# Moving value statistics into a projection, reordering two stages, and loading a convolution's input halves once: a five-stage float32 kernel on one Trainium2 core

## The chip, the core and the metric

The kernel runs on one core of one Trainium2 chip. The core has a matrix engine (PE, or TensorE), a vector engine (DVE), a scalar engine (ACT), a general engine (POOL), a queue engine (SP) that here only issues transfers, and 16 DMA engines. They run side by side and wait for each other through semaphores. The metric is the device time of one launch in microseconds (us), as a median of several runs. Everything is float32.

## The reference

The input is `x` of 32 sequences, 512 tokens, 256 channels. The output is the input plus an attention-like layer plus a feed-forward layer with 4-bit rounding, both of the normalized input. The kernel does the feed-forward layer first and keeps `x + ffn` in `acc_d`. What matters of the other layer:

```
q, k, v = silu(conv4(x @ Wq)), silu(conv4(x @ Wk)), silu(conv4(x @ Wv))     # causal, one filter per channel
delta   = chunked delta rule of q, k, v, beta                              # a scan over chunks of 32 tokens
long, short = conv64(v), conv5(v)                                          # causal, one filter per channel
head_stats(t) = per head: mean, variance, mean |t|, l2 norm; averaged over the 4 heads
gates   = softmax(mlp([x, head_stats(short), head_stats(long), head_stats(delta), head_stats(v)]))
o       = gates . (short, long, delta, v) + static * sigmoid(x @ Wres + bres) * short
og      = sigmoid(mlp([x, head_stats(o), head_stats(v)]))
attn    = rmsnorm(o * og) @ Wo
out     = x + attn + ffn                                                    # the layers read layernorm(x)
```

The statistics of `v` depend on `v` alone, so they can be taken wherever `v` is at hand.

## The kernel before

One program of six stages, each in its own block; a stage begins when all engines have left the one before.

- `constants` (0 to 109 us of the span) loads and rounds the weights. Its SP queue also writes `bands_d`, a 16 MB table of the long and short filters (L278), and zeros one column of `v_second_d` (L282, from the tile `zv`), then waits until these writes have landed.
- `ffn` (to 1317 us) is the feed-forward layer over 128 tiles. The change leaves it alone.
- `project` (to 1988 us) handles one sequence per step. PE multiplies the six 128-channel slices of q, k and v (`qkv`, L947), ACT scales by the first tap (`tap`, L871), DVE (five slices, `conv`, L797 and L799) and POOL (one) add the other three taps, ACT applies silu (L886, L889). PE transposes values and keys back to token rows (`turn`), ACT copies the values to `p_vt` (`values`), DVE scales the keys (`keys`), and PE and DVE form the chunks' products `p_gm` (`gram`, L1012 and L847). For each sequence SP issues, in this order: the load of the next input (L719), the stores of q, of `v_d`, four of `v_first_d`, four of `v_second_d` (L730), of `br_d`, of `k_d`, of `qkT_d`, and sixteen of `gram_d` (L746). Each engine's order is a list of (lag, step) pairs at the end of its function: lag 2 means that in step t the engine does this for sequence t - 2. Tiles that are stored have two buffers, so DVE's `gram` of sequence n waits until the `gram_d` stores of n - 2 have landed.
- `local_convs` (to 2360 us) computes the 64-tap and 5-tap filters as matmuls with band matrices (L1170), in 8 rounds of 512 matmuls: 64 channels times half of the sequences per round. A tile of 128 tokens needs its own tokens and the 64 before it, so the window tile `l_win` holds the values twice: part w = 1 as (first half, second half) of each tile, part w = 0 as (second half of the tile before, first half of this one). SP loads both parts from `v_first_d` and `v_second_d`, four transfers of 1 MB a round (L1070), the band matrices (4 MB for each two rounds, L1083) and stores the results (two of 2 MB a round, L1091). ACT copies the results out of PSUM in 16 pieces a round (`take`, L1150), and PE may be four pieces ahead of it. DVE inverts matrices meanwhile; POOL's queue loads and stores these, 512 KB each way per 24 us.
- `scan` (to 3023 us) is the chunked recurrence. The change only moves the place of its statistics in `moments_d`.
- `mix` (to the end) handles one sequence per step: DVE takes `bn_stats` of short, values and long (L1755), ACT their mean absolute values (L1883, `accum_out`), POOL turns them into moments, DVE into features; PE runs the two small networks (L1965, L1978, L1991, L1995, then `logit` L2002 and `gate` L2008 with 4 and 1 columns per matmul), DVE combines the four paths (L1805, L1796), and PE projects the result (`output`, L1955). The order is again a list of (lag, step) pairs per engine.

In the trace each float32 matmul of the program stands as two instructions, so `x8` in the program's order is `x16` in the trace.

## Time and profile before

| | us |
|---|---|
| median of 3 runs (3723.6 to 3733.82) | 3723.64 |
| the profiled execution | 3738.9 |
| its span | 3737.4 |

| stage | us from the span's start | PE busy | DVE busy | ACT busy | DMA share |
|---|---|---|---|---|---|
| constants | 0 to 109 | 12 | 32 | 17 | 0.97 |
| ffn | 109 to 1317 | 1159 | 1030 | 579 | 0.19 |
| project | 1317 to 1988 | 593 | 495 | 509 | 0.61 |
| local_convs | 1988 to 2360 | 301 | 270 | 133 | 0.91 |
| scan | 2360 to 3023 | 589 | 458 | 175 | 0.66 |
| mix | 3023 to 3738 | 639 | 632 | 495 | 0.57 |

Read it by rows: over a stage the engine with the largest busy time is a candidate for what bounds it, but only the waits tell. Register and DMA-issuing instructions are not counted as busy, so the SP queue has no column at all; it has to be read from its own timeline. "DMA share" is how much of the time the 16 DMA engines moved packets on average. PE's busy time depends on the clock that it was granted.

### The profile page before, as it was taken

Reading aid. Unit: us, or ns where it says so; the run is one execution under the profiler, and the core shown is the slowest. Engines: PE = TensorE matmul, PEld = TensorE weight load, DVE = VectorE, ACT = ScalarE, POOL = GpSimd, SP = SyncE. Lnnn points to the kernel's source line nnn. Section 1 sums busy time; section 2 is a strip of 40 time slices with the busy share of each in tenths; the row PEclk is TensorE's granted clock in tenths of the full one; section 3 lists DMA queues with packets and bytes.
Section 4 is the critical chain, followed back from the end, with each engine's and each line's share of the span. In section 5 each row is a group of like instructions: output and inputs, shape, how many; then the busy total and the mean of one; then the engine's idle time right before and its main releaser. Section 6 shows DMA issues by size and latency. Waiting matters only on the chain. (4 is left out here: it accounts for less than half of the span.)

```text
span 3737.4 us, 77392 instructions
## 1 busy us (share of the span) xinstructions
PE 3292.4 (88%) x23650; PEld 2334.1 (62%) x23650; DVE 2917.0 (78%) x8029; ACT 1908.1 (51%) x4369; POOL 1515.6 (41%) x2110
## 2 busy tenths in 40 slices
PE   1699999999999989999984899599999949999998
PEld 0466666666666635454444889488788835666655
DVE  3688888888888767877865995388865649999996
ACT  1344444444444468888861334122222337777775
POOL 0354544444445456666640000322322214454543
PEclk9999999999999999999986999799898968888888
DMA  9211111111111136666667998676676645656662
GB/s 220 68 56 56 56 56 57 59 57 58 56 56 56 52 107 174 179 173 175 183 172 182 308 281 242 160 165 158 154 167 158 144 141 164 200 170 193 181 183 74
DMA packets 779033, 518.58 MB, mean 139 GB/s; under 512 B 399496, under 2 KB 730400, under 8 KB 775712
## 3 DMA queue, kind: packets, MB, share of 16 engines
q1 hardware_dynamic: 764432, 484.48, 48.6%
q0 software_dynamic: 9600, 29.37, 2.3%
q8 instruction: 145, 2.38, 0.3%
q10 hardware_dynamic: 4752, 1.50, 0.2%
q14 instruction: 104, 0.85, 0.1%
HBM read 308.93 MB, written 223.02 MB: 142 GB/s over the span
## 5 line engine op out<-in xcount | busy, mean ns | idle before, releaser
L635 PE MATMUL banks<-wgu,f_xT 128*128 128x352 f32 x2048 | 642.1, 467 | 27.2 <-ACT f_xT L579 23.6
L635 PEld LDWEIGHTS banks<-wgu,f_xT 128*128 128x128 f32 x2048 | 380.0, 190 | 251.7 <-issue 59.2
L947 PE MATMUL banks<-p_xT,wqkv 128*128 128x512 f32 x768 | 374.1, 610 | 40.9 <-DVE p_y L799 28.1
L653 PE MATMUL banks<-wd,f_hT 128*128 128x256 f32 (+1 forms) x1536 | 377.5, 387 | 2.6 <-ACT f_hT L603 2.6
L1170 PE MATMUL banks<-l_win,l_band 128*64 128x64 f32 x4096 | 301.3, 335 | 73.5 <-DMA l_band<-bands_d 49.6
L1170 PEld LDWEIGHTS banks<-l_win,l_band 128*64 128x64 f32 x4096 | 299.0, 169 | 75.9 <-issue 71.4
L653 PEld LDWEIGHTS banks<-wd,f_hT 128*128 128x128 f32 (+1 forms) x1536 | 280.7, 189 | 98.7 <-issue 42.5
L797 DVE SCALAR_TENSOR_TENSOR p_y<-banks,taps,p_y 128x511 f32<-128x511 f32 x320 | 238.9, 747 | 93.7 <-ACT p_y L871 88.1
L608 ACT COPY f_dn<-banks 128x256 f32<-128x256 f32 x128 | 47.8, 374 | 511.1 <-PE banks L653 511.1
L1150 ACT COPY l_loc<-banks 128x512 f32<-128x512 f32 x128 | 133.1, 1040 | 256.4 <-PE banks L1170 256.4
L495 POOL TENSOR_TENSOR f_rs<-f_rs,nhalf 128x1 f32<-128x1 f32 x128 | 75.7, 591 | 426.1 <-DVE f_rs L529 426.1
L947 PEld LDWEIGHTS banks<-p_xT,wqkv 128*128 128x128 f32 x768 | 131.7, 191 | 173.9 <-issue 98.9
L1755 DVE BATCH_NORM_STATS2 m_bn<-m_X 128x6 f32<-128x64 f32 x1536 | 203.2, 210 | 38.1 <-DMA m_X<-delta_d 24.1
L505 POOL TENSOR_TENSOR f_hq<-f_hq,f_hs 128x704 f32<-128x704 f32 x128 | 177.5, 1386 | 113.3 <-DVE f_hq L187 113.3
L1330 POOL TENSOR_TENSOR s_solver<-s_ib,s_br 32x512 f32<-32x512 f32 x128 | 137.3, 1073 | 198.6 <-DMA s_br<-br_d 191.8
L765 POOL TENSOR_SCALAR p_part<-p_up,taps 128x511 f32<-128x511 f32 (+2 forms) x96 | 150.6, 1569 | 160.3 <-ACT p_up L875 147.1
L1458 ACT COPY s_S<-banks 64x512 f32<-64x512 f32 x120 | 69.4, 578 | 270.6 <-PE banks L1562 270.6
L1955 PE MATMUL banks<-wo,m_ofT 128*128 128x256 f32 x512 | 202.2, 580 | 1.2 <-ACT m_ofT L1891 1.2
L500 POOL TENSOR_TENSOR f_xq<-f_xq,f_xs 128x256 f32<-128x256 f32 x128 | 168.2, 1314 | 58.5 <-DVE f_xq L187 53.9
L1955 PEld LDWEIGHTS banks<-wo,m_ofT 128*128 128x128 f32 x512 | 155.5, 311 | 37.3 <-ACT m_ofT L1891 1.4
L1796 DVE SCALAR_TENSOR_TENSOR m_o<-m_X,m_pr,m_o 128x256 f32<-128x256 f32 x384 | 172.4, 509 | 3.4
L1537 PE MATMUL banks<-s_r,s_solver 128*128 128x64 f32 x1024 | 143.4, 286 | 33.4 <-DVE s_r L1367 18.9
(240 smaller groups left out, 7694.3 us busy)
## 6 DMA issues: line engine op xcount, KB each, us to landing
loc_d<-l_loc SPq DMA_DIRECT2D x16, 2048.0 KB, 13.6
s_qk<-qkT_d SPq DMA_DIRECT2D x64, 512.0 KB, 6.6
m_X<-loc_d SPq DMA_DIRECT2D x64, 512.0 KB, 6.8
bands_d<-taps_d SPq DMA_DIRECT2D x4, 4096.0 KB, 38.0
f_x<-in_hidden_states SPq DMA_DIRECT2D x128, 128.0 KB, 2.1
xnT_d<-f_xT SPq DMA_DIRECT2D x128, 128.0 KB, 1.9
f_keep<-in_hidden_states SPq DMA_DIRECT2D x128, 128.0 KB, 2.0
acc_d<-f_dn POOLq DMA_DIRECT2D x128, 128.0 KB, 2.1
```

The costliest lines, as they stand in the source:

```text
L500: g.tensor_tensor(q3, q3, bc(xs[:, b, 1, :], QB, 2), ALU.mult).then_inc(xq_ready, 1)
L505: g.tensor_tensor(q3, q3, bc(hs[:, b, 1, :], QB, 2), ALU.mult).then_inc(hq_ready, 1)
L635: ins = t.matmul(psum[2 + 2 * m + half][:, 0:GH], xT[:, b, 2 + k, :], c["wgu"][:, k, at:at + GH], start=k == 0, stop=k == 1)
L653: ins = t.matmul(psum[1][:, 0:D], hT[0:w, b, k, :], c["wd"][0:w, k, :], start=k == 0, stop=k == 5)
L765: pool_chain.link(g.tensor_scalar(part[:, k:], up[:, 0:L - k], w[:, ORDER[0], 3 - k:4 - k], None, ALU.mult))
L797: conv_chain.link(v.scalar_tensor_tensor(yy[:, k:], uu[:, 0:L - k], w[:, i, 3 - k:4 - k], yy[:, k:], ALU.mult, ALU.add))
L947: ins = t.matmul(banks[:, p % 2, :], c["wqkv"][:, k, i // 2, (i % 2) * P:(i % 2 + 1) * P], xT[:, b, k, :], start=k == 0, stop=k == 1)
L1170: ins = nc.tensor.matmul(psum[i % 4][64 * w:64 * w + 64, at:at + T], lhsT, win[:, b, w, :, chan], start=True, stop=True)
L1537: ins = mm(own[g][m, DV * h:DV * h + DV], solver[m, j % 2, g, H * q + h, :], r_[m, g, DV * h:DV * h + DV], start=h == 0, stop=True, skip_g ...
L1755: ins = v.bn_stats(bn[:, (k * TPS + j) * H + h, :], path(b, k, j)[:, h, :])
L1796: ins = v.scalar_tensor_tensor(oj, path(b, k, j), pr[:, b % 2, j, WEIGHT[k]:WEIGHT[k] + 1], oj, ALU.mult, ALU.add)
L1955: ins = mm(psum[6 + j // 2][:, (j % 2) * D:(j % 2 + 1) * D], ofT[:, j, k, :], c["wo"][:, k, :], start=k == 0, stop=k == 1)
```

## The change

Three edits, and the orders that go with them.

1. **Value statistics in the projection.** `project` gets two new steps: `moments` on DVE, 16 `bn_stats` of `p_vt` per sequence, and `absolute` on ACT, four `Abs` with `accum_out` per sequence, both into a new tile `p_vs`. SP stores it (`store_moments`, one transfer more per sequence, after the sixteen of `gram_d`) beside the scan's statistics in `moments_d`, which has two rows per token now. In `mix` the steps `stats(VAL)` (16 `bn_stats` on DVE) and `absolute(VAL)` (four on ACT) are gone; POOL's moments read the values' part from the loaded tile, which has twice the size.
2. **Orders.** All four engines of `project` and of `mix` have new lists. In `project`, DVE's `gram` now has lag 3 for all four parts, the values are stored with lag 3, and ACT needs three table loads per sequence where it had four. In `mix` most small steps have one lag more.
3. **Halves loaded once.** `v_second_d` loses its column of zeros, and `constants` no longer writes it nor waits for its landing and that of `bands_d` (`local_convs` still waits for the latter). In `local_convs` SP loads only part w = 1 of the window, two transfers of 1 MB a round; ACT copies part w = 0 from it on the chip, in 16 pairs of copies of 64 partitions by 192 and by 256 elements. The pairs for round n + 1 stand between the `take`s of round n from the sixth on, behind a wait for the loads of round n + 1; PE's round n + 1 waits for all of them. The two strips that no tile precedes are zeroed once, by POOL.

In the SP queue of `project`, in a row before the change (one sequence):

```order
L719 DMA p_xT<-xnT_d 128x2x512
L723 DMA qkT_d<-p_cT 128x2x512
L727 DMA v_d<-p_vt 128x4x256
L730 DMA v_first_d<-p_vt 64x4x64 x4
L730 DMA v_second_d<-p_vt 64x4x64 x4
L733 DMA br_d<-p_br 128x4x12
L737 DMA k_d<-p_kt 128x4x256
L739 DMA qkT_d<-p_kk 128x2x512
L746 DMA gram_d<-p_gm 32x4x32 x16
```

and after it:

```order
L723 DMA p_xT<-xnT_d 128x2x512
L727 DMA qkT_d<-p_cT 128x2x512
L731 DMA v_d<-p_vt 128x4x256
L734 DMA v_first_d<-p_vt 64x4x64 x4
L734 DMA v_second_d<-p_vt 64x4x64 x4
L737 DMA br_d<-p_br 128x4x12
L741 DMA k_d<-p_kt 128x4x256
L743 DMA qkT_d<-p_kk 128x2x512
L750 DMA gram_d<-p_gm 32x4x32 x16
L755 DMA moments_d<-p_vs 128x4x25
```

Nothing left this queue and one issue was added at its end; the values now belong to the sequence of the keys.

On ACT in `local_convs`, after the change, in round 0 (before it, this is one row of `l_loc` copies and nothing else):

```order
L1180 COPY l_win<-l_win 64x192
L1181 COPY l_win<-l_win 64x256
L1200 COPY l_loc<-banks 128x4x128 x5
L1180 COPY l_win<-l_win 64x192
L1181 COPY l_win<-l_win 64x256
L1200 COPY l_loc<-banks 128x4x128
```

The first two rows end the 16 pairs of round 0. Then five results are taken; from the sixth on, one or two pairs for the next round stand ahead of each.

On PE in `mix`, one step before the change:

```order
L1947 MATMUL banks<-ident,m_of 128x128 x8
L1995 MATMUL banks<-m_foT,wog1s 128x512
L2002 MATMUL banks<-wg,m_g 128x4 x8
L2008 MATMUL banks<-wog,m_g 128x1 x4
L1955 MATMUL banks<-wo,m_ofT 128x256 x8
L1971 MATMUL banks<-ident,m_fe 16x128 x4
L1965 MATMUL banks<-m_xT,wg 128x512 x4
```

and after it:

```order
L2050 MATMUL banks<-m_foT,wog1s 128x512
L2010 MATMUL banks<-wo,m_ofT 128x256 x8
L2063 MATMUL banks<-wog,m_g 128x1 x4
L2057 MATMUL banks<-wg,m_g 128x4 x8
L2020 MATMUL banks<-m_xT,wg 128x512 x4
L2002 MATMUL banks<-ident,m_of 128x128 x8
L2026 MATMUL banks<-ident,m_fe 16x128 x4
```

The two groups of narrow matmuls still stand side by side, but they are followed by the network's 512-column matmuls and not by the output projection.

The core of the diff (the lists of orders are cut to DVE's of each stage):

```diff
@@ build, constants
-            v_second=dram("v_second_d", [4, 64, B, TPS + 1, 64]),
+            v_second=dram("v_second_d", [4, 64, B, TPS, 64]),
-            delta=..., moments=dram("moments_d", [NT, P, 1, 6 * H + 1]),
+            delta=..., moments=dram("moments_d", [NT, P, 2, 6 * H + 1]),
-            for q in range(4):
-                sp.dma_start(d["v_second"][q, :, :, 0, :], zv[:, :, :]).then_inc(padded, 16)
-            sp.wait_ge(padded, 128)
@@ project
+            def store_moments(n, b):
+                sp.wait_ge(v_summed, 2 * n + 2)
+                sp.wait_ge(v_abs, 4 * n + 4)
+                sp.dma_start(vs_d[n], vs[:, b, :, :]).then_inc(vs_out[b], 16)
-            unrolled(B, [(0, load), (2, store_q), (2, store_values), (3, store_keys), (4, store_gram)])
+            unrolled(B, [(0, load), (2, store_q), (3, store_values), (3, store_keys), (4, store_gram), (4, store_moments)])
+            def moments(i):
+                def f(n, b):
+                    if i == 0:
+                        before(dve, vs_out, n, b, 1)
+                    dve.wait_ge(v_taken, 2 * n + i + 1)
+                    for j in (2 * i, 2 * i + 1):
+                        for h in range(H):
+                            ins = v.bn_stats(vs[:, b, j, 6 * h:6 * h + 6], vt[:, b, j, DV * h:DV * h + DV])
+                    ins.then_inc(v_summed, 1)
+                return f
-            pipeline(dve, B, [(2, keys(1)), (3, gram(3)), (0, conv(1)), (0, conv(2)), (1, biases), (0, conv(3)), (2, negate),
-                              (2, gram(0)), (2, gram(1)), (0, conv(4)), (1, scales), (1, keys(0)), (0, conv(5)), (2, gram(2))])
+            pipeline(dve, B, [(3, negate), (1, conv(2)), (3, gram(0)), (3, gram(1)), (2, scales), (1, conv(3)), (1, conv(4)),
+                              (3, gram(2)), (3, gram(3)), (1, conv(5)), (2, keys(0)), (2, keys(1)), (3, moments(0)),
+                              (3, moments(1)), (0, conv(1)), (1, biases)])
@@ local_convs, SP
-                for w in range(2):
-                    second = d["v_second"]...[bass.ds(q, 64), seqs, w:w + TPS, :]
-                    first = d["v_first"]...[bass.ds(q, 64), seqs, :, :]
-                    for rows, src in ((slice(64 * w, 64 * w + 64), second), (slice(64 - 64 * w, 128 - 64 * w), first)):
-                        sp.dma_start(win[rows, b, w, :, :]..., src...).then_inc(win_in[b], 16)
+                past(sp, shifted, n, 2, G)
+                for half, name in enumerate(("v_first", "v_second")):
+                    sp.dma_start(win[64 * half:64 * half + 64, b, 1, :, :]..., src...).then_inc(win_in[b], 16)
@@ local_convs, ACT
+            def shift(n, b, i):
+                s, j = i * TPS, TPS - 1
+                nc.scalar.copy(win[0:64, b, 0, s + 1:s + TPS, :], win[64:P, b, 1, s:s + j, :]).then_inc(moved, 1)
+                nc.scalar.copy(win[64:P, b, 0, s:s + TPS, :], win[0:64, b, 1, s:s + TPS, :]).then_inc(shifted, 1)
             def take(n, b):
...
+                wait = 5
                 for i in range(2 * NBATCH):
+                    if n + 1 < ROUNDS and i >= wait:
+                        if i == wait:
+                            act.wait_ge(win_in[1 - b], (n + 1 - (1 - b)) * 16 + 32)
+                        for k in range((i - wait) * G // (2 * NBATCH - wait), (i - wait + 1) * G // (2 * NBATCH - wait)):
+                            shift(n + 1, 1 - b, k)
                     act.wait_ge(conv_ready, 2 * NBATCH * n + i + 1)
@@ local_convs, PE
+                pe.wait_ge(shifted, G * (n + 1))
+                pe.wait_ge(moved, G * (n + 1))
@@ mix
-    BNS, ABS = (SHORT, VAL, LONG), (LONG, SHORT, VAL)
+    BNS, ABS = (SHORT, LONG), (LONG, SHORT)
-            unrolled(B, [(3, stats_out), (0, stats(SHORT)), (2, logits), (4, gate), (0, stats(VAL)), (1, features),
-                              (0, stats(LONG)), (2, weights), (4, gate_factor), (3, features2), (5, finish), (2, combine)], 4)
+            unrolled(B, [(2, weights), (4, gate_factor), (1, features), (3, features2), (0, stats(SHORT)), (0, stats(LONG)),
+                              (2, combine), (2, stats_out), (1, logits), (5, finish), (3, gate)], 4)
```

## Rows read from the trace of the kernel before

**Rows 1.** Windows: us, busy of each engine (instructions), PEclk, DMA share, GB/s.

```profile
1500.00:1600.00 100.00, 93.48 (x502) 49.33 (x501) 79.73 (x134) 82.56 (x125) 65.16 (x53) 1.00 0.65 173
3200.00:3400.00 200.00, 194.47 (x717) 123.77 (x715) 193.50 (x948) 148.91 (x467) 100.48 (x275) 0.84 0.62 184
```

**Rows 2.** SP's timeline in the projection: start, length, line, transfer, count.

```profile
1600.17 0.40 SPq L719 DMA_DIRECT2D p_xT<-xnT_d  x1
...
1601.63 4.31 SPq L730 DMA_DIRECT2D v_first_d<-p_vt  x4
...
1608.67 0.55 SPq L733 DMA_DIRECT2D br_d<-p_br  x1
...
1610.40 8.93 SPq L746 DMA_DIRECT2D gram_d<-p_gm  x16
1619.42 0.40 SPq L719 DMA_DIRECT2D p_xT<-xnT_d  x1
```

**Rows 3.** Waits of the SP queue, 1500 to 1900 us, all there are.

```profile
SPq L737 <- DVE p_kt L828: 2.8, 10, 0.4
```

**Rows 4.** Groups of instructions, 1500 to 1900 us: busy, mean ns, idle before them.

```profile
L847 DVE TENSOR_TENSOR p_gm<-banks,p_nb 128x512 f32<-128x512 f32 x84 | 55.7, 684 | 35.4 <-DMA gram_d<-p_gm 35.4
```

**Rows 5.** SP's timeline at the projection's second step, before its queue is full.

```profile
1365.94 2.88 SPq L730 DMA_DIRECT2D v_first_d<-p_vt  x4
```

**Rows 6.** SP's timeline in `constants`.

```profile
21.02 55.41 SPq L278 DMA_DIRECT2D bands_d<-taps_d  x4
76.48 27.13 SPq L282 DMA_DIRECT2D v_second_d<-zv  x4
```

**Rows 7.** Tile `zv`: its transfers (last starts at 100.3) and their time to landing.

```profile
L282 SPq DMA_DIRECT2D v_second_d<-zv x4: 2848/3080/17995, 76.5 to 100.3; - x4
DMA to landing us min/median/max: 8.0/8.8/22.6
```

**Rows 8.** Timeline of all engines at the start of `ffn`.

```profile
112.04 0.43 DVE L525 BATCH_NORM_STATS2 f_st<-f_x 128x6 f32<-128x256 f32 x1 [57.28 <-DMA f_x<-in_hidden_states]
```

**Rows 9.** PE's timeline in `local_convs`.

```profile
2018.70 74.91 PE L1170 MATMUL banks<-l_win,l_band 128*64 128x64 f32 x1024 [47.61 <-DMA l_band<-bands_d]
...
2274.04 71.92 PE L1170 MATMUL banks<-l_win,l_band 128*64 128x64 f32 x980 [2.09 <-issue]
```

**Rows 10.** Windows right after the issue of round 4's stores at 2224.94 us.

```profile
2228.00:2236.00 8.00, 8.00 (x114) 8.00 (x112) 7.30 (x21) 3.99 (x4) 0.13 (x1) 1.00 0.97 399
2236.00:2244.00 8.00, 8.00 (x114) 8.00 (x112) 7.34 (x20) 3.25 (x4) 0.00 (x0) 1.00 1.05 246
2244.00:2252.00 8.00, 8.00 (x113) 8.00 (x111) 7.26 (x21) 3.60 (x4) 0.48 (x1) 1.00 1.07 205
```

**Rows 11.** Groups of ACT copies, whole span: busy, mean ns, idle before.

```profile
L1150 ACT COPY l_loc<-banks 128x512 f32<-128x512 f32 x128 | 133.1, 1040 | 256.4 <-PE banks L1170 256.4
L1465 ACT COPY s_u<-banks 128x256 f32<-128x256 f32 x128 | 47.6, 372 | 199.2 <-PE banks L1537 199.2
L602 ACT COPY f_hT<-banks 128x128 f32<-128x128 f32 x128 | 35.7, 279 | 0.0
```

**Rows 12.** PE's timeline in `mix`.

```profile
3300.43 6.59 PE L1955 MATMUL banks<-wo,m_ofT 128*128 128x256 f32 x16
3307.60 0.61 PE L1971 MATMUL banks<-ident,m_fe 128*16 128x128 f32 x4 [0.58 <-DVE m_fe L1766]
3308.05 3.60 PE L1965 MATMUL banks<-m_xT,wg 128*128 128x512 f32 x8
...
3328.10 0.61 PE L1971 MATMUL banks<-ident,m_fe 128*16 128x128 f32 x4 [0.58 <-DVE m_fe L1766]
...
3566.29 5.09 PE L1955 MATMUL banks<-wo,m_ofT 128*128 128x256 f32 x16
```

**Rows 13.** Window inside the first of these; columns as in rows 1.

```profile
3303.00:3304.00 1.00, 1.00 (x4) 0.73 (x4) 1.00 (x9) 0.00 (x0) 0.75 (x4) 0.50 1.09 382
```

**Rows 14.** DVE's timeline in `mix`.

```profile
3305.17 2.12 DVE L1755 BATCH_NORM_STATS2 m_bn<-m_X 128x6 f32<-128x64 f32 x16
```

More of the change, by code:

```diff
@@ L1099, in _ @@
         def _(pool):
+            for b in range(2):
+                early = win[0:64, b, 0, :, :].rearrange("p (s j) c -> p s j c", j=TPS)[:, :, 0, :]
+                nc.gpsimd.memset(early, 0.0).then_inc(edges, 1)
             def units(n, j):
@@ L2009, in gate @@
                 ins.then_inc(Z["og_ready"], 1)
[L2011 to L2012 removed]
+            unrolled(B, [(3, hidden2_stats), (5, output), (3, gate), (1, logit), (0, hidden), (4, turn_of), (0, turn_fe),
+                             (2, turn_fo), (2, hidden2), (0, hidden_stats)], 4)
 NAMES = {"hidden_states": "L0_attn_hidden_states", "w_gate": "L0_ffn_w_gate", "w_up": "L0_ffn_w_up", "w_down": "L0_ffn_w_down"}
```

108 lines of the change are left out of this document (63 added, 45 removed).

## The prediction, on record before the changed kernel ran

> **What bounds the kernel now.** I read the stages' table first, then each touched stage by its waits, since a busy share hides the queue that issues transfers. The sum is made against the profiled execution, 3738.9 us, which lies 15 us above the median of 3723.64; I take differences over unchanged.
>
> `project`: PE is busy 93.5 of 100 us and DVE 79.7 [rows 1], which looks like PE's stage. But DVE loses 35.4 us in 400 to the landing of `gram_d` stores [rows 4], and the SP queue, which issues these, waited 2.8 us in the same 400 [rows 3]. Its timeline is gapless: one sequence from 1600.17 to 1619.42 us, 19.25 us, of which 8.93 are the sixteen `gram_d` issues [rows 2]. SP's issue time sets the step of 19.25 us. Behind it stand PE with 0.935 x 19.25 = 18.0 us, ACT with 15.9, DVE with 15.3.
>
> `constants`: the engines stand idle until 112.04 us [rows 8] while SP writes the bands and the zeros.
>
> `local_convs`: 1024 matmuls take 74.9 us, 37.5 a round of 512, and from the first matmul to the end of the last of eight rounds, 2346.0, there are 327.3 us, 27 more than 8 x 37.5; the first seven rounds so take 41.4 each from start to start [rows 9]. Between rounds PE waits for loads, and in places for nothing that the profile names.
>
> `mix`: DVE is busy 193.5 of 200 us and PE 194.5, at a mean clock of 0.84 [rows 1]. A step takes 3328.10 - 3307.60 = 20.50 us. DVE has no gap; PE waits 0.58 us of it for DVE's features [rows 12]. So DVE bounds this stage and PE needs 19.9, partly because the clock is at half, 1.2 GHz, during the output projection [rows 13], right after the narrow matmuls of `logit` and `gate`: 16 matmuls of 256 columns take 6.59 us there, and 8 of 512 columns, the same work, 3.60 at 2.4 GHz [rows 12].
>
> **The change part by part.**
>
> *Zeros gone from `constants`.* SP's queue moves transfers in order. The first zero store landed 22.6 us after 76.5, at 99.1; the last 8.8 after 100.3, at 109.1 [rows 7]. Three of them took 10.0, so each takes 3.3 and the bands were through at 95.8. After the change SP leaves at 76.5, the end of the bands' issue [rows 6], and the first input queues behind them: 95.8 plus 1 to 2 us, 97.5, in place of 112.04. **-14.5 us**, from -12 (a slower landing behind the bands) to -16. Nothing hides it, since every engine waits there.
>
> *Projection.* Added on DVE: 16 `bn_stats`, 2.12 us for 16 [rows 14]; on ACT four `Abs` with a read of the accumulator, 4 x 0.59 = 2.4 us at most by the same pair in `mix`, less one table load of 1.3. That makes PE 18.0, DVE 15.3 + 2.1 = 17.4, ACT 17.0: all below 19.25. The new lags take DVE's wait for `gram_d` away (a whole step of slack), but the queue that it waited for stays. Added there: one issue of 512 pieces. The nearest row is `br_d`, 512 pieces, 0.55 us [rows 2]; its lower bound is 0.36, the shortest issue of that line. SP's step becomes 19.25 + 0.55 = 19.8. Times about 29 full steps: +16. Moving the values one lag later puts their 7 to 8 us into the drain but takes as much out of the fourth step, where SP had waited for them: 0. Of the 19.25, 4.31 are four `v_first_d` issues that take 2.88 when the queue is not full [rows 5]; the same three transfers of 512 KB still stand before them, so I keep the 1.4 us. **+16 us**, from +8 to +24.
>
> The Trainium skill says otherwise: "DMA: Bandwidth & Descriptors", section "Issuing engines are not separate DMA queues", calls the time that a sequencer takes to initiate a DMA usually small relative to the DMA itself. By that rule the engines set the step; the rows above speak against it, and it is the first rival below.
>
> *Local convolutions.* Before round 0, half the window's bytes are loaded, but 16 pairs of copies follow. No row shows a copy within SBUF; copies out of PSUM take 279 ns for 128 elements and 372 for 256 [rows 11], so 192 and 256 take 0.33 and 0.37 us, and back to back less by the overlap of some 0.07 each that rows of two show: 0.56 to 0.70 us a pair, I take 0.60, nearest to running back to back. 2 MB less at the rate below are -12, 16 pairs are +9.6: PE starts at about 2015 instead of 2018.7, **-3.5**.
>
> In the rounds DMA falls: 2 MB of 10 or so. But a wait is added to ACT, ahead of the sixth `take`, and behind it are queued eleven `take`s, the 16 pairs, and so PE, which may be four pieces ahead. The loads of round n + 1 are issued after the stores of round n - 1, which need that round's last `take`. Stores of 4 MB run at about 400 GB/s, 10 us; then the window's loads at 205 to 246 with the inversions' share, so 2 MB take 12 [rows 10]. With the last `take` at 1 us, the loads land about 24.5 us into the round (from 21, if the shorter list of transfers helps, to 27, as store and loads of other rounds suggest). From there ACT needs ten `take`s of 1.04 [rows 11] and 16 pairs of 0.60: 20.0 us. Then, and not before, PE's next round starts: 44.5 us a round against 41.4. PE reaches piece nine at 21 us, so it also waits in between, which costs nothing more. First round 37.5 (its successor's loads are issued at the start), six of 44.5, last 37.5: 342.0 against 327.3. **+15 us**, from -27 (PE alone, all gaps gone) to +30.
>
> *Mix.* DVE loses 2.04 of 20.50 us, so 18.5. ACT loses 2.4, and was not late. PE loses nothing: 19.9 with its low clock as it stands, 16.7 with none (6.59 - 3.43 = 3.2 less). PE is late next. The narrow groups stay adjacent, so the clock will fall again; what runs at 1.2 GHz is now the network's first matmuls, whose work is the same. In one step of the trace the low stretch was shorter and the output took 5.09 us instead of 6.59 [rows 12]; that happened when the narrow group stood elsewhere in time. A step that is no longer 20.50 us long will drift through such places, so I take the value between 18.5 and 20.0, 19.3. Times 31 steps: **-37 us**, from -13 (20.1) to -60 (18.6).
>
> `scan` reads and writes the same bytes: 0. Sum: -14.5 + 16 - 3.5 + 15 - 37 = **-24 us**: 3715 for the profiled execution, 3700 for the median.
>
> **The rivals.**
>
> *The projection follows its engines.* If SP's full-queue stalls vanish with the new order, its step is 18.4, and PE's 18.0 with a wait or two makes the same. For: PE, DVE and ACT all had slack and the wait on `gram_d` goes. Against: 2.8 us of waiting in 400 on SP. Then the stage gives -26 instead of +16: 3658. By the page's rule this is the outcome.
>
> *Local rounds at PE's speed.* If the loads land at 21 us or earlier and pairs take 0.56, a round is 39 or less, bounded by PE: -15 or more in place of +15, 3672. For: 16% less DMA traffic and contiguous pieces. Against: the loads ran at half of the stores' rate whichever piece size they had.
>
> *Slower than before.* The mechanism is ACT's wait ahead of the sixth `take`. Each microsecond by which loads or pairs are late comes six times. At 29 us for the landing and 0.70 for a pair a round takes 51: +54 in place of +15. With `mix` at 20.1 (its clock locked as before) the total is -24 + 39 + 24 = +39, 3763; with the wait alone at 27 and 0.70, +48 and -37, it is +6. It decides from a round of about 48.5 us on, or from `mix` at 20.1 with a round of 44.5 as forecast.
>
> *`mix` does not gain.* New order, new waits: PE's `logit` needs ACT's gelu, which needs the features of the step. At full clock PE reaches `logit` 1.7 us before DVE asks for it; at half clock it is late. Then 20.1 to 20.5 a step, total between -12 and 0: 3712 to 3724.
>
> **How the numbers follow.** Forecast as worked out, 3685 to 3712: 0.36. Projection by its engines: 0.12. Local rounds at PE's speed: 0.18. `mix` without gain: 0.20. Slower: 0.14. A measurement of this kernel tells 0.3%, 11 us, from no change. Faster than 3712.5: nearly all of the first three, 0.66; within: most of the fourth and a little of each neighbour, 0.19; slower: 0.15. The range takes in the two faster rivals and the fourth and leaves out the far ends: 3655 to 3735.
>
> **What would show it.** First DVE instruction of `ffn` at 97 to 98 us. In `project` an SP timeline without gaps, 19.8 us from one input load to the next, the `moments_d` issue 0.4 to 0.6, DVE's `p_gm` without a wait for `gram_d`, and PE waiting more, for its input. In `local_convs` ACT waiting once a round for `l_win`, PE idle in two places of a round, copies of about 0.3 us. In `mix` DVE idle about 0.8 us a step and PE without a wait for features, with the low clock in the 512-column matmuls. It is wrong if SP shows waits in `project`, if ACT never waits for `l_win`, or if PE's low stretches become more.

## The result, and the profile after

| | before | after |
|---|---|---|
| median, us | 3723.62 | 3682.26 |
| range of 4 runs each | 3720.06 to 3733.82 | 3675.82 to 3685.86 |
| the profiled execution | 3738.9 | 3685.86 |
| its span | 3737.4 | 3684.4 |

The ratio of the times is 0.9881, with a 95% interval of 0.986 to 0.9902: 41 us less. Between the two profiled executions it is 53 us, since that of before lay 15 us above its median. The stages, from each one's first instruction or transfer to that of the next; the last column is the median over the profiles of the experiments below that leave the stage as the changed kernel has it, with the changed kernel's own:

| stage | before | after | difference | forecast | later profiles |
|---|---|---|---|---|---|
| constants | 112.0 | 102.9 | -9.1 | -14.5 | 98.2 |
| ffn | 1206.3 | 1206.9 | +0.6 | 0 | 1207.9 |
| project | 670.2 | 682.2 | +12.0 | +16 | 686.1 |
| local_convs | 372.5 | 413.5 | +41.0 | +11.5 | 412.9 |
| scan | 662.7 | 643.3 | -19.4 | 0 | 646.5 |
| mix | 713.7 | 635.6 | -78.1 | -37 | 629.8 |

The measured 3682.26 us lies in the stated range, just below the 3685 to 3712 of the forecast itself. `constants` and `project` went about as forecast. `local_convs` lost much more and `mix` won much more, and `scan`, whose work the change leaves alone, became shorter.

**Constants.** DVE's first instruction in `ffn` on the timeline, answering to [rows 8]:

```profile
102.85 0.43 DVE L526 BATCH_NORM_STATS2 f_st<-f_x 128x6 f32<-128x256 f32 x1 [48.80 <-DMA f_x<-in_hidden_states]
```

The input still queues behind the bands. In nine of the ten later profiles with this stage it stands at 95.4 to 98.8.

**Projection.** SP's timeline (start, length, line, transfer, count), one sequence, answering to [rows 2]:

```profile
1510.78 0.45 SPq L723 DMA_DIRECT2D p_xT<-xnT_d  x1
...
1520.82 8.94 SPq L750 DMA_DIRECT2D gram_d<-p_gm  x16
1529.86 0.38 SPq L755 DMA_DIRECT2D moments_d<-p_vs  x1
1530.34 0.45 SPq L723 DMA_DIRECT2D p_xT<-xnT_d  x1
```

The row is still gapless, and one sequence takes 19.56 us where it took 19.25. SP waited once in 1500 to 1900 us, for 0.4 us. One sign did not come as foretold: DVE still waits for the landing of `gram_d` stores, half as long as the 35.4 us before, in the same 400 us (total us, times, longest):

```profile
DVE p_gm L853 <- DMA gram_d<-p_gm: 18.1, 17, 1.5
```

DVE's load rose as forecast without becoming the bound; the window that answers to the first of [rows 1] (busy time and count of PE, PE's weight loads, DVE, ACT, POOL, then the granted clock, the DMA share and GB/s):

```profile
1500.00:1600.00 100.00, 95.91 (x500) 49.81 (x500) 91.86 (x217) 84.49 (x165) 65.02 (x52) 1.00 0.70 178
```

**Local convolutions.** PE's timeline, three runs of matmuls, with the idle time before each and what ended it, answering to [rows 9]:

```profile
2206.74 21.34 PE L1225 MATMUL banks<-l_win,l_band 128*64 128x64 f32 x288 [5.54 <-ACT l_win L1181]
2233.10 16.61 PE L1225 MATMUL banks<-l_win,l_band 128*64 128x64 f32 x224 [5.02 <-ACT l_loc L1200]
2255.22 21.34 PE L1225 MATMUL banks<-l_win,l_band 128*64 128x64 f32 x288 [5.51 <-ACT l_win L1181]
```

From 2206.74 to 2255.22 is one round, 48.5 us (the six such rounds take 49.1 on average, the first 38.8), with two pauses of PE: after nine pieces (288 matmuls), and at the end. ACT's timeline in the same round says why:

```profile
2218.75 1.03 ACT L1200 COPY l_loc<-banks 128x512 f32<-128x512 f32 x1 [1.31 <-PE banks L1225]
2231.23 0.35 ACT L1180 COPY l_win<-l_win 64x192 f32<-64x192 f32 x1 [11.44 <-DMA l_win<-v_second_d]
2231.60 0.40 ACT L1181 COPY l_win<-l_win 64x256 f32<-64x256 f32 x1
2232.03 1.02 ACT L1200 COPY l_loc<-banks 128x512 f32<-128x512 f32 x1
...
2254.69 0.40 ACT L1181 COPY l_win<-l_win 64x256 f32<-64x256 f32 x1
2255.12 1.07 ACT L1200 COPY l_loc<-banks 128x512 f32<-128x512 f32 x1
```

It took five results, then stood 11.44 us until the next window had landed, 24.5 us into the round (2231.23 - 2206.74), and from there needed 24.0 us without a gap for ten takes and sixteen pairs of copies. PE's next round begins 0.1 us after the last copy.

**Mix.** The second window of [rows 1] now, and DVE's timeline there:

```profile
3200.00:3400.00 200.00, 192.34 (x831) 122.57 (x831) 191.40 (x919) 153.71 (x439) 117.28 (x318) 0.95 0.68 211
```

```profile
3311.30 0.35 DVE L1821 TENSOR_REDUCE m_fe<-m_w 128x48 f32<-128x192 f32 x1
3311.68 0.20 DVE L1881 TENSOR_REDUCE m_fo<-m_w 128x12 f32<-128x48 f32 x1
3311.92 4.15 DVE L1810 BATCH_NORM_STATS2 m_bn<-m_X 128x6 f32<-128x64 f32 x32
3315.99 1.41 DVE L1860 TENSOR_TENSOR m_o<-m_X,m_c 128x256 f32<-128x256 f32 x4
3317.43 5.38 DVE L1851 SCALAR_TENSOR_TENSOR m_o<-m_X,m_pr,m_o 128x256 f32<-128x256 f32 x12
...
3328.84 0.35 DVE L1821 TENSOR_REDUCE m_fe<-m_w 128x48 f32<-128x192 f32 x1
```

A step is 17.54 us (3328.84 - 3311.30), without a gap on DVE, against 20.50 in [rows 12]. Of the 2.96 us, 2.04 are the sixteen `bn_stats` that left (the 32 that remain take 4.07 from start to start). The rest is in the combination of the paths. The groups of these instructions, 3200 to 3600 us (busy, mean ns, idle before), first of before and then of after:

```profile
L1796 DVE SCALAR_TENSOR_TENSOR m_o<-m_X,m_pr,m_o 128x256 f32<-128x256 f32 x228 | 103.2, 513 | 2.0
L1805 DVE TENSOR_TENSOR m_o<-m_X,m_c 128x256 f32<-128x256 f32 x78 | 42.6, 603 | 0.0
```

```profile
L1851 DVE SCALAR_TENSOR_TENSOR m_o<-m_X,m_pr,m_o 128x256 f32<-128x256 f32 x264 | 116.7, 501 | 2.3
L1860 DVE TENSOR_TENSOR m_o<-m_X,m_c 128x256 f32<-128x256 f32 x88 | 31.0, 414 | 0.0
```

The four `TENSOR_TENSOR` of a step cost 0.76 us less and the twelve others 0.14 less: 2.04 + 0.76 + 0.14 = 2.94, nearly all of it. In 31 steps 2.96 us would be 92; from DVE's first `m_fe` to its last it is 77, since the first steps are shorter than a full one in both kernels, and a few of the changed kernel's are longer, up to 20.3 us. In part of those DVE's logits wait for PE: 3.2 us, in 7 waits, between 3200 and 3600 us. What the `TENSOR_TENSOR`s ran beside before stands in DVE's and POOL's timelines there:

```profile
3312.58 2.17 DVE L1805 TENSOR_TENSOR m_o<-m_X,m_c 128x256 f32<-128x256 f32 x4
```

```profile
3311.28 2.50 POOL L1692 TENSOR_TENSOR m_of<-m_o,m_f 128x256 f32<-128x256 f32 x4 [6.57 <-DVE m_f L1844]
```

POOL's four multiplications overlap the first half of DVE's group. In the changed kernel they stand beside DVE's `bn_stats`. PE's timeline, answering to [rows 12]:

```profile
3311.71 0.61 PE L2026 MATMUL banks<-ident,m_fe 128*16 128x128 f32 x4 [1.26 <-DVE m_fe L1821]
...
3317.17 3.72 PE L2010 MATMUL banks<-wo,m_ofT 128*128 128x256 f32 x16
...
3323.32 3.68 PE L2020 MATMUL banks<-m_xT,wg 128*128 128x512 f32 x8
...
3334.71 5.41 PE L2010 MATMUL banks<-wo,m_ofT 128*128 128x256 f32 x16
```

The output projection that took 6.59 us at half clock takes 3.72 in one step and 5.41 in the next; the mean clock is 0.95 where it was 0.84, and in about half of the steps (11 of 23 between 3200 and 3600 us) PE waits for DVE's features.

### The profile page after: what moved, and what is told of

The parts are those of the page before. It is cut to its first block and busy times, and to the rows that moved or that the text cites. A ratio compares the mean times of both kernels' runs of the same rounds, so it can differ in the third digit from the quotient of the medians.

```text
span 3684.4 us, 77663 instructions
## 1 busy us (share of the span) xinstructions
PE 3228.5 (88%) x23650; PEld 2284.2 (62%) x23650; DVE 2894.0 (79%) x8028; ACT 1968.7 (53%) x4594; POOL 1530.4 (42%) x2112
## 5 line engine op out<-in xcount | busy, mean ns | idle before, releaser
L787 POOL TENSOR_TENSOR p_sq<-p_cT 128x512 f32<-128x512 f32 x128 | 133.0, 1040 | 137.3 <-ACT p_cT L905 137.3
L2020 PE MATMUL banks<-m_xT,wg 128*128 128x512 f32 x256 | 144.9, 718 | 28.7 <-DMA m_xT<-xnT_d 28.7
L1592 PE MATMUL banks<-s_r,s_solver 128*128 128x64 f32 x1024 | 140.9, 282 | 28.1 <-POOL s_solver L1385 14.5
L550 DVE TENSOR_TENSOR f_h<-f_sg,banks 128x704 f32<-128x704 f32 x128 | 113.5, 887 | 62.5 <-PE banks L636 62.5
```

Of the source, the lines that this page charges most:

```text
L1592: ins = mm(own[g][m, DV * h:DV * h + DV], solver[m, j % 2, g, H * q + h, :], r_[m, g, DV * h:DV * h + DV], start=h == 0, stop=True, skip_g ...
L2020: mm(psum[2 + m][:, :], c["wg1"][:, k, m * P:(m + 1) * P], xT[:, b, k, :], start=k == 0, stop=False)
```

## The experiments

Each ratio is to the runs of the kernel before on the same chip, with its 95% interval. By the ratio above, the changed kernel itself stands at 3686, 3683, 3673 and 3682 us beside the four values that before had there (3730.53, 3727.56, 3717.62, 3726.04). Stages are named with the times of each run's own profile.

### The local round

**The window loaded whole again** (no copies; the strip zeroed by POOL, no column of zeros):

```diff
-                for half, name in enumerate(("v_first", "v_second")):
-                    sp.dma_start(win[64 * half:64 * half + 64, b, 1, :, :].rearrange("p t c -> p (t c)"),
-                                 src.rearrange("p s j c -> p (s j c)")).then_inc(win_in[b], 16)
+                for rows, w, name, k, m in ((slice(0, 64), 0, "v_second", 1, TPS - 1), (slice(64, 128), 0, "v_first", 0, TPS),
+                                            (slice(0, 64), 1, "v_first", 0, TPS), (slice(64, 128), 1, "v_second", 0, TPS)):
+                    sp.dma_start(to[w][rows, :, 64 * k:64 * (k + m)],
+                                 src[name][:, :, 0:m, :].rearrange("p s j c -> p s (j c)")).then_inc(win_in[b], 16)
```

> The changed kernel with the local convolutions' window loaded whole again: four transfers of about 1 MB a round, no copies on ACT and no wait of ACT for loads. There is no column of zeros in memory; the strip that no tile precedes is zeroed once by POOL, so the constants stage keeps its saving. Theory (ACT is the path: it waits ahead of the sixth take until the loads land 24.5 us into the round, then needs ten takes of 1.06 and sixteen pairs of copies of 0.83): without it a round is 41.4 us again instead of 49, first matmul to last end 327 us instead of 371, PE's start in the stage 3 us later. Sum -41: 3641 us. Rival (the rounds are long because the window's loads, now contiguous and from two tables, land late by themselves): rounds stay at 47 or more, 3670 to 3682 us.

Measured: 3630.71 us, 0.9731 (0.969 to 0.9772), 55 below the changed kernel. The stage took 357.9 us, the eight rounds 315 instead of 371, 39.4 each. The copies on ACT with their wait were the whole loss, and more: the rounds are also 12 us below those of before (327). Part of this can be that the change also wrote ACT's loop over the rounds out in full, and that the loads come without the fifth column. But the kernel before with just these two things (below) has this stage's code letter for letter, and its eight rounds took 322 us, so 7 of the 12 us come from outside the stage's code. Their cause stays open.

**ACT's wait moved from the sixth to the eleventh take:**

```diff
-                wait = 5
+                wait = 10
```

> The changed kernel with one number changed: ACT's wait for the next window and the copies stand ahead of the eleventh take of a round instead of the sixth. Theory: the loads still land about 24.5 us in, ten takes are done by then, so six takes of 1.06 and sixteen pairs of 0.83 remain: 24.5 + 19.6 = 44.1 us a round instead of 49, and PE loses its pause in the middle of the round. Six rounds: -27 to -30, 3653 us. Rival (the copies themselves are not on the path, the landing is): a round keeps 48 to 49 us, 3682 us. Second rival (with all sixteen pairs at the end of the round, PE's last pieces wait for takes behind pairs): 46 to 47 us a round, 3668 us.

Measured: 3657.55 us, 0.9803 (0.9765 to 0.984), stage 386.6. On PE's timeline the pause in the middle of the round is gone, and a round is 43.5 us (43.9 on average; the second line is cut off by the window):

```profile
2238.44 37.74 PE L1225 MATMUL banks<-l_win,l_band 128*64 128x64 f32 x512 [5.63 <-ACT l_win L1181]
2281.92 18.41 PE L1225 MATMUL banks<-l_win,l_band 128*64 128x64 f32 x247 [5.74 <-ACT l_win L1181]
```

So it is ACT's remaining work after the landing that sets the round, as in the forecast's formula: five takes fewer behind the wait, 5.2 us less a round.

**Window loads ahead of the stores in SP's queue:**

```diff
-            pipeline(sp, ROUNDS, [(0, load), (0, bands), (1, store)])
+            pipeline(sp, ROUNDS, [(1, bands), (0, load), (2, store)])
```

> The changed kernel with SP's order in the local convolutions changed: the window loads of round n + 1 are issued ahead of the stores of round n - 1, not behind them. The wait and the copies on ACT stay where they are. Theory: 2 MB at about 200 GB/s land 11 to 14 us into the round, near the sixth take, so ACT's stall is at most 2 us; ten takes and sixteen pairs, 23.9 us, then end at 38, PE's own speed of 37.5 plus a pair's delay: 39 us a round instead of 49. Six rounds: -58, 3624 us. Rival (the 4 MB of stores now run beside the loads, and the two share the engines, so that the loads land at 20 or later): 44 or more, 3652 us or more.

Measured: 3613.65 us, 0.9688 (0.9647 to 0.9729), stage 353.0. The copies and the wait are all still there, but PE barely pauses (0.6 us for the last copy, and in two rounds some 3 us whose cause is not shown); its timeline, with the rounds 38.9 us on average:

```profile
2182.13 29.26 PE L1225 MATMUL banks<-l_win,l_band 128*64 128x64 f32 x401 [0.78 <-issue]
2211.96 37.68 PE L1225 MATMUL banks<-l_win,l_band 128*64 128x64 f32 x512 [0.58 <-ACT l_win L1181]
2252.80 7.50 PE L1225 MATMUL banks<-l_win,l_band 128*64 128x64 f32 x100 [3.16 <-issue]
```

The copies cost next to nothing once the loads they wait for come early. The transfers' place in SP's queue, behind 4 MB of stores that nobody was waiting for, made the wait.

### The projection's step

**One more issue per sequence**, the statistics stored twice, the second time to a spare table:

```diff
                 sp.dma_start(vs_d[n], vs[:, b, :, :]).then_inc(vs_out[b], 16)
+                sp.dma_start(spare_d[n], vs[:, b, :, :]).then_inc(vs_out[b], 16)
```

> The changed kernel with one more transfer per sequence in the projection: the tile of value statistics is stored a second time, to a spare table that nothing reads. It adds no work to PE, DVE, ACT or POOL. Theory (SP's issue time sets the projection's step of 19.56 us): each step grows by this issue, 0.38 to 0.55 us, times 30: +11 to +17, 3696 us; SP's timeline stays without gaps. Rival (the engines set the step and SP only looks full): +0 to +3, 3683 us.

Measured: 3698.47 us, 0.9908 (0.9878 to 0.9938), 12 above the changed kernel's 3686, with intervals that overlap; but the stage took 705.3 us against 682.2 to 687.0 in the seven profiles with its code unchanged. Of the 19 us, 14.5 lie in the 26 steps from the sixth input load to the last, 0.56 each, and the rest behind the last load. The issue itself is 0.51 with a gap of 0.1 behind it:

```profile
1530.89 0.51 SPq L758 DMA_DIRECT2D spare_d<-p_vs  x1
1531.49 0.45 SPq L725 DMA_DIRECT2D p_xT<-xnT_d  x1
```

**Five of the 31 issues moved to POOL's queue** (the recorded expectation says 29; the list above has 31):

```diff
-                    for j in range(TPS):
+                    for j in range(TPS - 1):
                         sp.dma_start(gram_d[n, q, j], gm[rows, b, j, :, rows]).then_inc(g_out[b], 16)
...
+            def store_some(n, b):
...
+                for q in range(4):
+                    pool.dma_start(gram_d[n, q, TPS - 1], gm[rows, b, TPS - 1, :, rows]).then_inc(g2_out[b], 16)
+                pool.dma_start(vs_d[n], vs[:, b, :, :]).then_inc(vs_out[b], 16)
```

> The changed kernel with five of SP's 29 transfers per sequence in the projection issued from POOL's queue: the four of gram_d for the last of the four tiles and the value statistics. Theory (SP's issue time sets the step): SP's list falls from 19.56 to 19.56 - 4 x 0.56 - 0.48 = 16.8 us, and the step to PE's 18.4 to 18.6, which two steps of the changed kernel already show; stage -30 to -36, 3653 us. Rival (the transfers, not their issue, set the step: the 16 DMA engines or their queue's depth): the same bytes and pieces take the same 19.6 us, 3686 us. Second rival (POOL pays 1 us or more for each issue and its conv is late): step 19 to 20.

Measured: 3651.57 us, 0.9785 (0.9768 to 0.9802), stage 651.7. The same bytes in the same pieces, 34 us less: 21 of them in the 26 steps, 11 behind the last input load. SP now has gaps (1519.65 to 1538.58 is a step of 18.9 us in its timeline, of which the work fills 18.0, not the 16.8 expected, since the twelve issues left took 0.64 us each instead of 0.56). It waits about 1.0 us a step for PE to release the input, and DVE's wait for `gram_d` is gone. POOL pays 3.0 us a step for the five issues, which nobody waits for:

```profile
1529.97 7.68 SPq L751 DMA_DIRECT2D gram_d<-p_gm  x12
1538.58 0.40 SPq L724 DMA_DIRECT2D p_xT<-xnT_d  x1
```

```profile
1529.28 2.23 POOL L792 DMA_DIRECT2D gram_d<-p_gm  x4
1531.50 0.78 POOL L793 DMA_DIRECT2D moments_d<-p_vs  x1
```

The two runs bound the stage from both sides: with an issue more it is longer, with five less shorter, and neither changes the work of PE, DVE or ACT or, to speak of, the bytes. POOL's transfers also go through a queue of their own, and no run separates that from the issue time; the run with one issue more stays in SP's queue, and its 0.56 us a step is what the issue took. The rule of the Trainium skill that the prediction set aside ("DMA: Bandwidth & Descriptors", section "Issuing engines are not separate DMA queues") allows that a second issuing engine saves sequencer time and calls it usually small; here it was 34 us of 686.

### Mix: statistics, order, or both

**Old order without the value statistics** (the four lists of before, less the two value steps; DVE's is shown):

```diff
-            unrolled(B, [(2, weights), (4, gate_factor), (1, features), (3, features2), (0, stats(SHORT)), (0, stats(LONG)),
-                              (2, combine), (2, stats_out), (1, logits), (5, finish), (3, gate)], 4)
+            unrolled(B, [(3, stats_out), (0, stats(SHORT)), (2, logits), (4, gate), (1, features),
+                              (0, stats(LONG)), (2, weights), (4, gate_factor), (3, features2), (5, finish), (2, combine)], 4)
```

> The changed kernel with mix's four lists of orders put back to those of the kernel before, less the two value steps that are gone. The changed kernel itself is at about 3686 us beside this chip's runs of the kernel before. Theory A (DVE alone sets mix's step, packed, and the new order only takes the tensor_tensor into m_o away from POOL's work, which costs DVE 0.77 + 0.13 us): the step is 20.50 - 2.06 = 18.44 us instead of 17.54, mix +28, 3714 us; the m_o tensor_tensor has a mean of about 610 ns as before. Theory B (the forecast's: without the new order PE is late behind its half-clock stretch): step 19.3 to 19.9, +55 to +73, 3741 to 3759 us, with DVE waiting for PE or PE for nothing.

Measured: 3743.75 us, 1.0043 (1.0014 to 1.0072); mix took 687.4 us. The size is that of theory B and the mechanism is neither's. A full step is 19.63 us. DVE waits once a step, for ACT:

```profile
3383.65 0.35 DVE L1821 TENSOR_REDUCE m_fe<-m_w 128x48 f32<-128x192 f32 x1 [1.39 <-ACT m_w L1950]
```

The features need ACT's square roots (`m_w`). On ACT's timeline these stand behind the exponentials of DVE's logits and a table load of 1.28 us:

```profile
3381.68 0.31 ACT L1926 ACTIVATE m_pr<-m_lg,temp 128x16 f32<-128x16 f32 x1 [3.77 <-DVE m_lg L1832]
3382.01 1.28 ACT L1950 ACT_TABLE_LOAD   x1
```

ACT itself waits for DVE's logits; on DVE the old list has the features right behind logits and gate, and the sixteen `bn_stats` of the values, 2.0 us, used to stand between and covered it. PE is not the releaser.

**New order with the value statistics kept** (the kernel before with the new lists; DVE's is shown):

```diff
-            unrolled(B, [(3, stats_out), (0, stats(SHORT)), (2, logits), (4, gate), (0, stats(VAL)), (1, features),
-                              (0, stats(LONG)), (2, weights), (4, gate_factor), (3, features2), (5, finish), (2, combine)], 4)
+            unrolled(B, [(2, weights), (4, gate_factor), (1, features), (3, features2), (0, stats(SHORT)), (0, stats(VAL)),
+                              (0, stats(LONG)), (2, combine), (2, stats_out), (1, logits), (5, finish), (3, gate)], 4)
```

> The kernel before with the new lists of orders in mix and nothing else: the values' bn_stats stay on DVE in mix (between those of short and long) and the values' Abs on ACT. Theory A (DVE's packed work sets the step; order only moves the tensor_tensor into m_o out of POOL's way): 20.50 - 0.90 = 19.60 us a step, mix -28, 3702 us against this chip's 3730; the m_o tensor_tensor has a mean of about 420 ns. Rival (the order matters only once the statistics are gone, or through PE's clock alone): step 20.5, 3730 us, or, where PE's clock is what the order helps, DVE waits less than before but before there were no waits, so no gain either.

Measured: 3702.50 us, 0.9914 (0.9882 to 0.9945); mix 694.3. The `TENSOR_TENSOR` into `m_o` has a mean of 414 ns here and of 593 in the run with the old order, so it is the order that makes it short. A full step is 19.69 us, 0.8 less than before. The stage is 19 us shorter, not the 28 of theory A, so that the total came out at 3702 is in part chance. From DVE's first `m_fe` to its last there are 621.9 us before, 603.4 here (-18.5), 596.4 with the old order and no value statistics (-25.5), and 544.7 with both (-77.2). The parts add up to -44; the other 33 come only together. These spans differ by 3 us among three profiles of the old mix, and by 7 among eight of the new.

**POOL's multiplications held until DVE combines:**

```diff
             def scale_heads(n, b):
+                pool.wait_ge(Z["bn_done"], min(n + 5, B))
```

> The changed kernel with one wait added on POOL in mix: its four 128x256 multiplications (m_of, scale_heads) start only when DVE's bn_stats of the step are done, that is when DVE begins the tensor_tensor into m_o, as they did in the kernel before. Nobody needs m_of that early. Theory (POOL's tensor_tensor and DVE's tensor_tensor into m_o slow each other): that group goes from 0.42 back to about 0.6 us each, DVE's step +0.8 us, mix +25, 3711 us. Rival (the time of that instruction has another cause, such as which buffers it reads): it stays at 0.42 and the total at 3686 us.

Measured: 3708.11 us, 0.9955 (0.9931 to 0.9979), mix 655.1. The stage's loss is what was expected (570.4 us from the first `m_fe` to the last, 31 steps, instead of 544.7: 0.83 each; a full step is 18.71 instead of 17.54), but at the neighbouring instruction. POOL's first multiplication starts 0.3 us into the `TENSOR_TENSOR`s, which stay at 1.41 us for four; the slow ones are the `SCALAR_TENSOR_TENSOR`s behind them, 6.54 instead of 5.38, and POOL's own four, 3.85 instead of 2.32. DVE's and POOL's timelines:

```profile
3357.85 1.41 DVE L1861 TENSOR_TENSOR m_o<-m_X,m_c 128x256 f32<-128x256 f32 x4
3359.30 6.54 DVE L1852 SCALAR_TENSOR_TENSOR m_o<-m_X,m_pr,m_o 128x256 f32<-128x256 f32 x12
```

```profile
3358.14 3.85 POOL L1748 TENSOR_TENSOR m_of<-m_o,m_f 128x256 f32<-128x256 f32 x4 [4.11 <-DVE m_bn L1811]
```

So DVE's instructions with two tiles as inputs and POOL's multiplications slow each other, and not so DVE's `bn_stats`, whose 32 took 4.15 us beside POOL's four in the changed kernel. Here POOL's began behind DVE's `TENSOR_TENSOR`s and these kept their time; before, POOL's began 1.3 us ahead of them, and it was they that were slow. That the head start decides this is read from the overlaps; no run varies it alone. The Trainium skill ("SBUF — State Buffer", section "Who interferes with whom") has this rule: a DVE instruction with two SBUF inputs contends with one of GpSimd that reads SBUF, and one with at most one SBUF input, outside the two-port modes, does not. The traces agree, at 0.8 to 1.2 us a step. The prediction did not use the rule.

### Tables and the scan

**moments_d with two rows in the kernel before:**

```diff
-            delta=dram("delta_d", [NT, P, D]), moments=dram("moments_d", [NT, P, 1, 6 * H + 1]),
+            delta=dram("delta_d", [NT, P, D]), moments=dram("moments_d", [NT, P, 2, 6 * H + 1]),
```

> The kernel before with moments_d of two rows per token, of which the scan writes and mix reads the second; the first is never written. This is the one thing that the change does to the scan. In the profiles the scan took 662.7 and 659.2 us where the table has one row, and 642.7 to 657.6 in eight profiles where it has two. Theory (the difference is the clock that PE was granted, 0.90 and 0.91 in the slow ones and 0.91 to 0.92 in the others): no change, 3728 us, ratio 1.000, and a scan of 645 to 663 that goes with the clock. Rival (the rows' distance makes the small writes cheaper): scan about 649, total -12, 3716 us. It is also a second look at all stages that the change touches, as they were before.

Measured: 3722.22 us beside 3717.62, 1.0018 (0.9983 to 1.0054), no difference. The scan took 671.2 us, the longest of all, at a clock of 0.89; so the rows are not why it is shorter in the changed kernel. The run told something else. Mix's window, 3200 to 3600 us, of the kernel before and of this one, whose mix has the same instructions:

```profile
3200.00:3600.00 400.00, 387.27 (x1439) 248.20 (x1437) 386.91 (x1908) 295.46 (x925) 199.03 (x545) 0.84 0.63 186
```

```profile
3200.00:3600.00 400.00, 357.89 (x1459) 226.59 (x1458) 387.09 (x1894) 293.95 (x911) 202.38 (x555) 0.91 0.62 184
```

PE is busy 29 us less at a clock of 0.91 instead of 0.84, DVE is the same, and mix takes 711.2 us instead of 713.7. PE's low clock hardly counted.

**The column of zeros gone from the kernel before** (with the loads of the first experiment, and ACT's loop over the rounds written out in full):

```diff
-            for q in range(4):
-                sp.dma_start(d["v_second"][q, :, :, 0, :], zv[:, :, :]).then_inc(padded, 16)
-            sp.wait_ge(padded, 128)
```

> The kernel before with only the column of zeros gone, and not the copies: v_second_d has four columns per sequence, the constants stage neither writes zeros nor waits for them and for the bands, the local convolutions load the window whole in four transfers and POOL zeroes the strip once. Projection, its order and mix are those of the kernel before. Theory: constants 98 us instead of 112 to 116, local 358 instead of 371, nothing else: -27, ratio 0.993. On the scan, which took 659 to 671 us in three profiles of kernels with the old tables and projection and 638 to 658 in nine with the new: if it is v_second_d's shape, the scan is 650 or less here and the total another 12 us lower, 0.990; if it is something of the projection's or no cause in the tables, the scan stays at 659 to 671.

Measured: 3703.93 us, 0.9929 (0.9902 to 0.9956). Constants 95.4, local 364.9, scan 654.3. The saving in `constants` is real and needs no copies on ACT.

**v_second_d of the old size in the changed kernel:**

```diff
-            v_second=dram("v_second_d", [4, 64, B, TPS, 64]),
+            v_second=dram("v_second_d", [4, 64, B, TPS + 1, 64]),
```

> The changed kernel with v_second_d of the old size: five columns per sequence, the last one never written nor read. All transfers keep their bytes; the window's second half comes in pieces of 1 KB at a distance of 1.25 KB and not in one piece of 16 KB per row. Theory (the pieces' size does not set the loads' rate, and the table's size is not what makes the scan shorter): 3682 to 3688 us, local 413, scan 643 to 658. Rival (the old shape costs the scan its 12 us, and the local loads some): scan 660 or more, local 416 or more, 3698 us.

Measured: 3690.97 us, 0.9918 (0.9892 to 0.9945); local 413.9, scan 640.4. The table's shape is not what shortens the scan either, nor do pieces of 16 KB load faster than pieces of 1 KB to a degree that shows.

### Both remedies together

The changed kernel with the loads ahead of the stores and with five issues on POOL:

> The changed kernel with both edits that helped: in the local convolutions SP issues the window loads of round n + 1 ahead of the stores of round n - 1 (alone: 0.9688 of the time before), and in the projection five of 29 transfers per sequence are issued from POOL's queue (alone: stage 651.7 instead of 686 us). The two stages do not touch each other, so the theory is that the savings add: local 353 us, projection 652 us, 3578 us against about 3728 before (0.960). Rival (one was paid for by the other, for instance POOL's issues are late into the local stage): 3600 or more.

Measured: 3582.31 us, 0.9633 (0.9604 to 0.9663), 3.7% below the kernel before and 2.5 points more than the change alone. Projection 651.9, local 352.2: the savings add. This version beats both kernels.

## Why the prediction was right, and where it was not

The total came out inside the range and 18 us below the forecast value, on the side that was thought likeliest. That it came so near is in part luck. Between the two profiled executions the local stage lost 30 us more than forecast, while `mix` gained 41 more and the scan 19, for which the forecast had nothing.

- **Constants, -14.5: right.** The changed kernel's own profile shows -9.1, but the median of the later ones, 98.2, is 0.7 from the forecast of 97.5, and the kernels before had 112.0 to 116.0.
- **Projection, +16: the mechanism was right, the size in part by luck.** SP's list sets the step, the two runs show it from both sides, and the first rival is dead with them. The added issue took 0.38 us, near the lower bound of 0.36, not 0.55. From the sixth input load to the last, 26 steps, the kernels with the old projection took 503 to 505 us and the later profiles of the changed one 514 (its own 511), so a step grew by 0.37 us and not by 0.55. The time behind the last input load grew by 9 us, from 79 to 88, and the start shrank by 3, from 86 to 83; the prediction had set these two off to nothing. The wait for `gram_d` was halved and not taken away, although `gram` has a lag more.
- **Local, before round 0, -3.5: right**, -3.2, though the prediction's own terms, -12 and +9.6, add up to -2.4.
- **Local rounds, +15: the mechanism was right, one term was mis-sized.** In the round shown the loads landed 24.5 us in, as stated (the terms given for it, 1, 10 and 12, make 23), and takes were 1.04. The pair of copies was taken at 0.60, "nearest to running back to back", with an overlap that these copies do not have. It measured 0.82 to 0.84 (0.357 and 0.412 us, each with a gap of 0.02 to 0.03 behind it). Sixteen of them are 13.3 instead of 9.6, ten takes with their gaps 10.7 instead of 10.4, so 24.0 instead of 20.0: four microseconds, six times. That is 24 of the 29 us by which the rounds exceed the forecast (371 instead of 342); the rest is a first round of 38.8 instead of 37.5 and landings that were later in other rounds, which on average took 49.1. The pair lay outside the range of 0.56 to 0.70 that was set for it. The rival "slower" named 48.5 us as the round from which the total would turn; the rounds took 48.3 to 50.8, and the total was saved by `mix`. That rival and the forecast were one mechanism. (With a landing at 27 and pairs of 0.70 its formula gives +39 for the rounds and 0 for the total, where it says +48 and +6.)
- **Mix, -37: the step that failed is "PE is late next".** It gave PE 16.7 to 19.9 us and took 19.3 for the step. The bound of 19.9 let PE's clock stay low whatever the step, but PE's busy time gives way: in the kernel before it went from 387 to 358 us in 400 with the clock, and the step stayed. In the changed kernel PE mostly has the high clock and waits for DVE's features in 11 of 23 steps, 1.26 us in the one shown; DVE's logits wait for PE in 7 of them, 3.2 us in all. So PE is late now and then, and does not set the step. The second part that failed is DVE's own 18.5: it left out that DVE's combination ran beside POOL's multiplications. That is 0.90 us a step: that the order gives 0.8 of it is shown, that POOL is the reason is read from the overlap and from the run that held POOL back, which slowed the neighbouring instruction. The full step was 17.54, below the range's lower end of 18.6.
- **Mix, what the order is for.** The fourth rival, new waits by the new order, had it backwards. Its total was also wrong: with `mix` at -12 to 0 the other terms leave +1 to +13, so 3724 to 3737 and not 3712 to 3724. The old order would have brought the wait, of the features for ACT's roots, and nearly half of the gain: 33 of 77 us exist only when both are changed. I had priced the removal and not asked what the removed work had covered.
- **Scan, 0: not explained.** Four profiles of kernels with the old projection show 654.3 to 671.2 us, ten with the changed one 638.3 to 657.6. The longer ones go with a lower granted clock of PE, 0.89 to 0.91 against 0.91 to 0.93, at the same instructions. Neither table's shape does it. What sets the clock there stays open. Some of it may be the 15 us by which the profile of before lay above its median.

## What to carry to other kernels

Read the queue that issues transfers like an engine: here moving five of 31 issues elsewhere was worth 34 us, and putting two others ahead of stores that nobody awaited was worth 72. When work is taken off a packed engine, ask what it covered on the others and what it ran beside, since here these came to 1.4 and 0.9 us a step beside the 2.0 of the work itself. A wait that is put into the middle of an engine's list holds all that is queued behind it until the landing, so count that tail with measured durations, and move the wait's cause earlier before moving the work.

## What the hardware did that was not expected

- ACT's copies from SBUF to SBUF, 64 partitions by 192 and 256 elements, took 357 and 412 ns and did not overlap, where its `Abs` in `mix` start 0.10 us before the accumulator's read ahead of them has ended. The Trainium skill ("ScalarE: Activation LUTs", section "What ACT_TABLE_LOAD costs") gives 186 ns and 0.833 ns an element for an `ACTIVATE` with immediate scale and bias, which makes an estimate of 346 and 399 ns, close to both; its overlap of some 93 ns between neighbouring ones is seen at the `Abs` and not at these copies.
- POOL's `COPY` of 128x8 elements, 0.19 us at its shortest, took 1.19 us in the changed kernel, where it began beside the `TENSOR_TENSOR`s into `m_o`, and 0.38 us in the run that held POOL's multiplications, where it came beside the instructions behind them.
- Issuing one of the `gram_d` transfers took POOL 0.56 us (2.23 for four), the same as SP (8.94 for sixteen), but that of `moments_d` 0.78 us, twice SP's 0.38.
